# Eight key evictions of an attention block move from VectorE to ScalarE and GpSimd

## The chip, the cores and the metric

The kernel runs on one core of a Trainium2 chip. A core has a matrix engine (TensorE, PE in the profile), a vector engine (VectorE, DVE), an activation engine (ScalarE, ACT), a general engine (GpSimd, POOL), an engine that here only issues DMAs (SyncE, SP), an on-chip memory SBUF of 128 partitions, and the accumulator memory PSUM in eight banks, which PE writes and DVE and ACT read. Each engine works through its own queue in order; across engines, an instruction waits on semaphores that others increment. The metric is the device time of one execution in microseconds (us), the median over runs.

## The reference

The input is 64 signals of 750 samples. Each is cut into 10 overlapping patches of 128 samples, so there are 640 tokens, 10 to a signal.

```
h = patches @ W.T + b                                  # 640 tokens x 512
h = h + attn(layernorm(h))                             # differential attention, causal, within the 10 tokens of a signal
h = h + ffn(layernorm(h))

attn(x): q, k, v = x @ wq.T, x @ wk.T, x @ wv.T        # q, k: 1024 wide, v: 512
         16 score maps of 64 columns, softmax each; map[head] - lambda * map[head + 8]
         out = map @ v; RMS norm over groups of 8; * (1 - L_INIT); @ wo.T
ffn(x):  square(relu(x @ T(w_fc).T)) @ T(w_proj).T     # T: weights made ternary by a threshold on their mean magnitude
```

## The kernel before

The patch projection is folded into the weights of q, k and v ahead of time (PE, lines 895 to 913), so that q, k and v come straight from the patches: a folded weight mh + ml times the patches ph + pl, in three products that are summed (the fourth, ml times pl, is left out). The layer norm's row scale enters late. For a token it is one number; `r_b` holds it for all tokens, the same row in each partition.

The tokens form 11 groups g of 60 tokens (`NG`, `GTOK`); the first half is groups 0 to 5 (360 tokens), the second half groups 6 to 10 (300 columns). The list `uses` (line 259) holds the products in order: the 16 q and k products of the first half, each 128 output rows, alternating q, k, q, k; three value products; then the same 16 for the second half, u = n_first to n_second - 1, and three more value products. Each product goes into one of three PSUM banks (`ring`), and `project` (L915) lets a product start only when the one three places before it is evicted. ACT evicts q products with the bias into `qt` (L458). DVE evicts k products into `kt` in one operation that adds the bias and multiplies by `r_b` (L673), and value products into `v` (L676).

All 16 products of the second half, and the value products behind them, are spread over the loop on the score groups: `fill` says which of them PE issues, and the evicting engines evict, in which group. For g = 0 to 5 these are 2, 3, 3, 2, 3 and 3 products; among them one k product for g = 0, 1, 3 and 4, and two for g = 2 and 5. The values follow one each for g = 6, 7 and 8.

In the loop, group g runs as follows. PE sums a mask and 16 small q-by-k products into a score bank (`scores`, L952), then issues its share of `fill`, then transposes or applies older groups. DVE takes the row maximum (L691, `mx`) and subtracts it (L694, `e`), evicts its share of `fill`, and then does the row sums of the group before (L699 to L701: `ssum`, `sinv`, `ratio`). ACT does the exponential of `e` (L467), evicts its share, and puts in passes over the feed-forward weights (L423 signs, L426 magnitudes). POOL combines the two softmax maps of a group once `ratio` is there (`combine`, L364 and L366), into `a`, which PE transposes (L973); ACT evicts that (L473, `ats`) and PE applies it to the values (`apply`, L977). The scores of g = 0 and g = 6 wait until all q and k of their half are evicted. SP loads wo into the place of `mt` (whose last column holds the biases), and so waits until the last q and k are evicted (L303, L304).

Of the kernel before, what the change touches and what calls it, by code (L numbers as in the profile page):

```python
# [35 lines left out]
ALU = mybir.AluOpType  # L36
# [11 lines left out]
GTOK = 6 * NPATCH  # L48
GP = 64
NG = -(-TOK // GTOK)  # L50
NT = -(-NG // 2)
TOKG = NG * GTOK
NPAIR = 2 * NH // 2
# [14 lines left out]
HALF_G = (6, NG - 6)  # L68
# [12 lines left out]
def audio_block(nc, xT, w_pos, w_col, b, lam, wqkv, wo, w_fc, w_proj, out):  # L81
    with ExitStack() as ctx:
        def at(name, shape, dtype, offset):
            return nc.alloc_sbuf_tensor_at(name, shape, dtype, offset=offset)

        def sem(name):
            return ctx.enter_context(nc.semaphore(name))
# [4 lines left out]
        def region(size):  # L92
            start = top[0]
            top[0] += (size + 31) // 32 * 32
            return start
# [7 lines left out]
        r_b = at("r_b", [P, TOKG], F32, region(4 * TOKG))  # L103
# [46 lines left out]
        qt = at("qt", [P, NPAIR, TOKG], F32, rqd)  # L150
# [9 lines left out]
        kt = at("kt", [P, NPAIR, TOKG], F32, rkt)  # L160
# [47 lines left out]
        ring = bank[5:8]  # L208
# [23 lines left out]
        dg_rdy, rb_mm, rb_rdy, rk_rdy = sem("dg_rdy"), sem("rb_mm"), sem("rb_rdy"), sem("rk_rdy")  # L232
        dv_rdy, cv_mm, cv_rdy = sem("dv_rdy"), sem("cv_mm"), sem("cv_rdy")
        ring_mm = sem("ring_mm")
        q_ev = sem("q_ev")
        kv_ev = sem("kv_ev")
        s_mm, d_rdy, e_rdy, rat_rdy, a_rdy = sem("s_mm"), sem("d_rdy"), sem("e_rdy"), sem("rat_rdy"), sem("a_rdy")
        at_mm, at_rdy, av_mm, on_rdy = sem("at_mm"), sem("at_rdy"), sem("av_mm"), sem("on_rdy")
# [20 lines left out]
        uses = [("qk", 0, c) for c in QK_ORDER] + [("v", T, 0) for T in range(3)]  # L259
# [5 lines left out]
        fill = [n_first + (n_second - n_first) * i // HALF_G[0] for i in range(HALF_G[0] + 1)]  # L265
        fill += range(n_second + 1, n_uses + 1)
        fill += [n_uses] * (NG + 1 - len(fill))

        def is_q(u):
            return uses[u][0] == "qk" and uses[u][2] < NPAIR  # L270

        def evacuated(u):

            n = sum(is_q(w) for w in range(u + 1))
            return (q_ev, n) if is_q(u) else (kv_ev, u + 1 - n)

        def groups(half):
            return (0, HALF_G[0]) if half == 0 else (HALF_G[0], NG)
# [10 lines left out]
        @block.sync  # L289
        def _(sp):  # L290
            sp.dma_start(wpos[:, :, :], w_pos).then_inc(ld_wpos, 16)
            sp.dma_start(pt[:, :], xT).then_inc(ld_x, 16)
            sp.dma_start(wcol[:, :], w_col).then_inc(ld_wcol, 16)
            sp.dma_start(wqkv_s[:, 0, :, :], wqkv[0]).then_inc(ld_qkv[0], 16)
            sp.dma_start(b_b[:, :], b.partition_broadcast(P)).then_inc(ld_b, 16)
            for f in range(1, NPC):
                sp.dma_start(wqkv_s[:, f, :, :], wqkv[f]).then_inc(ld_qkv[f], 16)
            sp.dma_start(lamt[:, :, :, :], lam.partition_broadcast(P)).then_inc(ld_lam, 16)
            sp.wait_ge(fold_mm, NPC // 2)
            sp.dma_start(fc_raw[:, :, :], w_fc).then_inc(ld_fc, 16)  # L300
            sp.wait_ge(fold_mm, NPC)
            sp.dma_start(proj_raw[:, :, :], w_proj).then_inc(ld_proj, 16)
            sp.wait_ge(q_ev, 2 * NPAIR)  # L303
            sp.wait_ge(*evacuated(n_second - 1))  # L304
            sp.dma_start(wo_s[:, :, :], wo).then_inc(ld_wo, 16)
            for n, (i, d0, d1) in enumerate(OUT_PIECES):
                sp.wait_ge(o_rdy, n + 1)
                sp.dma_start(out[i][:, d0:d1], orow[n % 2][:, 0:d1 - d0]).then_inc(st_out[n % 2], 16)
            for n in range(2):
                sp.wait_ge(st_out[n], 16 * len(range(n, len(OUT_PIECES), 2)))  # L310
# [3 lines left out]
        def _(pool):  # L314
            n = [0]

            def link(ins):
                n[0] += 1
                ins.then_inc(pchain, 1)
                pool.wait_ge(pchain, n[0])  # L320
# [37 lines left out]
            def combine(g):  # L358
                T, i = divmod(g, 2)
                eg, ag = e[g % 3], a[T % 2]  # L360
                if T >= 2 and i == 0:
                    pool.wait_ge(at_mm, T - 1)
                pool.wait_ge(rat_rdy, g + 1)
                link(pool.tensor_tensor(eg[:, NHP:, :], eg[:, NHP:, :],  # L364
                                        ratio[:, g % 3, :].unsqueeze(2).to_broadcast([P, NHP, GP]), ALU.mult))
                pool.tensor_tensor(ag[:, :, i, :], eg[:, NHP:, :], eg[:, 0:NHP, :], ALU.add).then_inc(a_rdy, 1)  # L366
# [9 lines left out]
            def wo_lo(k):  # L376
                pool.wait_ge(woh_rdy, k + 1)
                pool.tensor_tensor(wo_l[:, k, :], wo_s[:, k, :], wo_h[k][:, :].bitcast(F32),
                                   ALU.subtract).then_inc(wol_rdy, 1)

            for g in range(NG):
                combine(g)
                if g == 7:
                    wo_lo(0)
# [18 lines left out]
        def _(act):  # L403
# [48 lines left out]
            def evacuate(u0, u1):  # L452
                for u in range(u0, u1):
                    if is_q(u):
                        _, half, c = uses[u]
                        g0, g1 = groups(half)
                        act.wait_ge(ring_mm, u + 1)
                        act.activation(qt[:, c, g0 * GTOK:g1 * GTOK], ring[u % 3][:, 0:(g1 - g0) * GTOK],  # L458
                                       ACT.Identity, bias=mt[:, c, P:FW]).then_inc(q_ev, 1)

            evacuate(0, 3)
            m_hi(NPC - 1)
            evacuate(3, n_first)

            def exps(g):
# [62 lines left out]
            for g in range(NG):  # L528
                if g == NG - 1:
                    scale_keys(3)  # L530
                    wo_hi(2)
                    wo_hi(3)
                exps(g)
                if g in (4, 6, 8):
                    scale_keys((g - 4) // 2)
                evacuate(fill[g], fill[g + 1])
                if g >= 5 and g % 2 == 1:
                    output((g - 5) // 2)
                if g in (1, 3, 6):
                    sign_fc({1: 1, 3: 2, 6: 3}[g])  # L540
                if g in (0, 2, 5, 7):
                    abs_fc({0: 0, 2: 1, 5: 2, 7: 3}[g])
                if g == 8:
                    act.wait_ge(ring_mm, n_uses)
                    wo_hi(0)
                    wo_hi(1)
# [29 lines left out]
            for k in range(2 * HC):  # L576
                half, c = divmod(k, HC)
# [293 lines left out]
        def _(pe):  # L871
            def mm(o, l, r, start, stop):
                return pe.matmul(o, l, r, start=start, stop=stop, skip_group_check=True)  # L873
# [78 lines left out]
            def scores(g):  # L952
                if g in (0, HALF_G[0]):
                    u = (2 * NPAIR if g == 0 else n_second) - 1
                    nq = sum(is_q(w) for w in range(u + 1))
                    pe.wait_ge(q_ev, nq)
                    pe.wait_ge(kv_ev, u + 1 - nq)
                if g >= 2:
                    pe.wait_ge(d_rdy, g - 1)
                mm(s_acc[g % 2], ident_b[:, :], mask[:, :, :].rearrange("p c k -> p (c k)"), True, False)  # L960
                t = slice(g * GTOK, (g + 1) * GTOK)
                for c in range(NPAIR):
                    for r0 in (0, GP):
                        last = mm(s_acc[g % 2][r0:r0 + GTOK, c * GP:c * GP + GTOK], qt[r0:r0 + GP, c, t],
                                  kt[r0:r0 + GP, c, t], False, c == NPAIR - 1)
                last.then_inc(s_mm, 1)
# [60 lines left out]
            for g in range(NG):  # L1027
                scores(g)
                project(fill[g], fill[g + 1])
                if g >= 4 and g % 2 == 0:  # L1030
                    transpose_a((g - 4) // 2)
                if g >= 5 and g % 2 == 1:
                    if g == 9:
                        pe.wait_ge(*evacuated(n_uses - 1))
                        keep_busy(4)
                    apply((g - 5) // 2)
# [32 lines left out]
            for half in range(2):  # L1069
                t0, t1 = FFN_TILES[half]  # L1070
                pe.wait_ge(ztl_rdy, t1 - 1 if half == 0 else t1)
                for c in range(HC):
                    u = half * HC + c
# [64 lines left out]
```

## Time and profile before

| | before |
|---|---|
| median of 2 runs, us | 170.12 (169.48 and 170.76) |
| profiled execution, its time, us | 170.94 |
| its span, first to last instruction, us | 169.2 |
| mean granted TensorE clock, share of full | 0.98 |
| PE busy, share of span | 87% |
| DVE busy | 72% |
| ACT busy | 52% |
| POOL busy | 36% |
| k evictions on DVE (L673) | 16, 8.7 us |
| q evictions on ACT (L458) | 16, 8.2 us |

The profile is one execution. Busy shares are means over stages with different limits: the folding of the weights, the projections, the attention loop (some 46 to 82 us of the span), the output projection and the two feed-forward products. The engine that is busiest over the span need not be the one that a stage waits for; the chain of waits and the rows of a stage say that.

### The profile page before, as it was taken

How to read it: one execution, taken by the hardware profiler on the slowest of the kernel's cores; microseconds unless marked ns; L12 is line 12 of the kernel's file. 1: busy time of each engine (PE TensorE's matmuls, PEld its weight loads, DVE VectorE, ACT ScalarE, POOL GpSimd, SP SyncE). 2: the span in 40 equal slices, each digit the busy share in tenths (PEclk: the TensorE clock that was granted, in tenths of full speed). 3: DMA queues.
4: the chain of work that ended last, by engine and by line, in shares of the span. 5: the costliest groups of instructions: out<-in, count | busy, mean ns of one | idle time of the engine just before them, and what ended most of it. 6: DMA issues, size and time to landing. Idle time of an engine off the chain costs nothing.

```text
span 169.2 us, 3364 instructions
## 1 busy us (share of the span) xinstructions
PE 146.4 (87%) x1313; PEld 113.2 (67%) x1319; DVE 121.6 (72%) x244; ACT 87.1 (52%) x195; POOL 61.2 (36%) x78
## 2 busy tenths in 40 slices
PE   1799999999999889988864999388999497999993
PEld 1449999978888767777753888276566374544472
DVE  0159873556879998999999998983879999821121
ACT  3100343563249768796895778186897455500000
POOL 6700000000003453348446599960557566400000
PEclk9999999999999999999999699959999999999999
DMA  5999749278000005100000000000000000011111
GB/s 167 238 394 413 300 126 407 87 266 355 5 4 0 4 2 190 62 4 0 4 0 2 2 0 4 0 0 0 0 4 2 0 0 0 4 62 62 62 62 62
DMA packets 3471, 14.18 MB, mean 84 GB/s; under 512 B 512, under 2 KB 768, under 8 KB 3072
## 3 DMA queue, kind: packets, MB, share of 16 engines
q1 hardware_dynamic: 3456, 13.98, 22.6%
q8 instruction: 10, 0.16, 0.4%
q14 instruction: 5, 0.04, 0.1%
HBM read 12.67 MB, written 1.31 MB: 83 GB/s over the span
## 4 chain that ended last, share of the span: by engine, by line
PE 49%; DVE 38%; ACT 5%; issue 3%; DMA 3%; POOL 1%; SPq 0%; DVEq 0%; POOLq 0%; ACTq 0%
PE bank L873 31%; PE o_ps L873 14%; DVE gl L844 5%; DVE e L694 4%; DVE mx L691 4%; DVE qproj L686 4%; DVE ssum L699 3%; DMA wcol<-w_col 3%; DVE ms L707 2%; DVE wo_l L733 2%; DVE lshift L770 2%; PE bank L1013 1%; DVE kt L673 1%; DVE lx L763 1%; DVE bnst L758 1%
## 5 line engine op out<-in xcount | busy, mean ns | idle before, releaser
L364 POOL TENSOR_TENSOR e<-e,ratio 128x256 f32<-128x256 f32 x11 | 6.7, 612 | 60.8 <-DVE ratio L701 60.7
L873 PE MATMUL bank<-zth,qfc 128*128 128x256 f16 (+2 forms) x84 | 22.3, 294 | 4.2 <-DVE ztl L751 2.1
L399 POOL TENSOR_TENSOR squ<-rel 128x384 f32<-128x384 f32 (+1 forms) x20 | 17.8, 890 | 16.6 <-ACT rel L582 9.8
L873 PE MATMUL bank<-ztl,qfc 128*128 128x256 f16 (+2 forms) x84 | 22.3, 293 | 0.0
L873 PE MATMUL o_ps<-qproj,gh 128*128 128x512 f16 (+1 forms) x60 | 19.6, 344 | 0.0
L873 PE MATMUL o_ps<-qproj,gl 128*128 128x512 f16 (+1 forms) x60 | 19.5, 343 | 0.0
L873 PE MATMUL bank<-wc,wqkv_s 128*128 128x129 f32 x160 | 19.3, 274 | 0.0
L873 PEld LDWEIGHTS bank<-wc,wqkv_s 128*128 128x128 f32 x160 | 18.7, 191 | 0.6 <-issue 0.5
L844 DVE TENSOR_TENSOR gl<-squ,gh 128x384 f16<-128x384 f32 (+1 forms) x20 | 16.7, 833 | 2.5 <-ACT gh L526 2.5
L436 ACT ACTIVATE mt<-bank 128x258 f32<-128x258 f32 x10 | 3.9, 386 | 20.7 <-PE bank L873 20.7
L866 DVE SCALAR_TENSOR_TENSOR orow<-o_ps,sout,h 128x512 f32<-128x512 f32 (+1 forms) x6 | 4.0, 662 | 14.6 <-PE o_ps L873 14.6
L873 PEld LDWEIGHTS bank<-zth,qfc 128*128 128x128 f16 x84 | 8.2, 98 | 9.0 <-ACT rel L582 3.7
L526 ACT ACTIVATE gh<-squ 128x384 f16<-128x384 f32 (+1 forms) x20 | 9.4, 468 | 8.3 <-POOL squ L399 8.3
L467 ACT ACTIVATE e<-e,rq 128x512 f32<-128x512 f32 x11 | 7.9, 721 | 10.8 <-DVE e L694 10.8
L873 PE MATMUL bank<-kt,qt 64*60 64x60 f32 x352 | 12.0, 218 | 1.2 <-issue 1.2
L873 PE MATMUL bank<-ph,mh 128*128 128x360 f32 (+1 forms) x32 | 11.6, 363 | 1.5 <-ACT qt L458 1.1
L873 PEld LDWEIGHTS bank<-kt,qt 64*60 64x60 f32 x352 | 10.5, 131 | 2.8 <-issue 2.8
L373 POOL TENSOR_TENSOR on<-on,ny 128x512 f32<-128x512 f32 (+1 forms) x6 | 8.8, 1495 | 5.8 <-DVE ny L728 5.8
L673 DVE SCALAR_TENSOR_TENSOR kt<-bank,mt,r_b 128x360 f32<-128x360 f32 (+1 forms) x16 | 8.7, 556 | 2.9 <-PE bank L873 2.8
L458 ACT ACTIVATE qt<-bank,mt 128x360 f32<-128x360 f32 (+1 forms) x16 | 8.2, 528 | 4.5 <-PE bank L873 4.5
L873 PE MATMUL bank<-pl,mh 128*128 128x360 f32 (+1 forms) x32 | 10.0, 314 | 0.0
L873 PE MATMUL bank<-ph,ml 128*128 128x360 f32 (+1 forms) x32 | 10.0, 313 | 0.0
(151 smaller groups left out, 352.4 us busy)
## 6 DMA issues: line engine op xcount, KB each, us to landing
wqkv_s<-wqkv SPq DMA_DIRECT2D x10, 512.0 KB, 10.6
fc_raw<-w_fc SPq DMA_DIRECT2D x1, 2560.0 KB, 9.2
proj_raw<-w_proj SPq DMA_DIRECT2D x1, 2560.0 KB, 10.4
wo_s<-wo SPq DMA_DIRECT2D x1, 1024.0 KB, 4.8
out<-orow SPq DMA_DIRECT2D x4, 256.0 KB, 2.0
pt<-xT SPq DMA_DIRECT2D x1, 320.0 KB, 3.1
wpos<-w_pos SPq DMA_DIRECT2D x1, 258.0 KB, 2.8
wcol<-w_col SPq DMA_DIRECT2D x1, 256.0 KB, 4.9
```

The lines of the kernel that those rows point to most:

```text
L364: link(pool.tensor_tensor(eg[:, NHP:, :], eg[:, NHP:, :], ratio[:, g % 3, :].unsqueeze(2).to_broadcast([P, NHP, GP]), ALU.mult))
L373: pool.tensor_tensor(w, w, y.unsqueeze(2).to_broadcast([P, 32 * n_gp, RMSW]), ALU.mult).then_inc(on2_rdy, 1)
L399: pool.tensor_tensor(squ[k % 2][:, 0:n_tok], r_, r_, ALU.mult).then_inc(squ_rdy, 1)
L458: act.activation(qt[:, c, g0 * GTOK:g1 * GTOK], ring[u % 3][:, 0:(g1 - g0) * GTOK], ACT.Identity, bias=mt[:, c, P:FW]).then_inc(q_ev, 1)
L467: act.activation(e[g % 3][:, :, :], e[g % 3][:, :, :], ACT.Exp, scale=rq8[:, g:g + 1]).then_inc(e_rdy, 1)
L526: act.activation(gh[:, c, t0 * P:t1 * P], squ[k % 2][:, 0:(t1 - t0) * P], ACT.Copy).then_inc(gh_rdy, 1)
L673: dve.scalar_tensor_tensor(kt[:, c - NPAIR, t0:t1], ring[u % 3][:, 0:t1 - t0], mt[:, c, P:FW], r_b[:, t0:t1], ALU.add, ALU.mult).then_inc( ...
L686: return dve.scalar_tensor_tensor(q, w, thr[:, k:k + 1], q, ALU.is_gt, ALU.mult)
L691: link(dve.tensor_reduce(mx[:, g % 2, :], s3, AX.X, ALU.max))
L694: dve.tensor_tensor(e[g % 3][:, :, :], s3, mx[:, g % 2, :].unsqueeze(2).to_broadcast([P, NPAIR, GP]), ALU.subtract).then_inc(d_rdy, 1)
L844: dve.tensor_tensor(gl[:, c, t0 * P:t1 * P], squ[k % 2][:, 0:(t1 - t0) * P], gh[:, c, t0 * P:t1 * P], ALU.subtract).then_inc(gl_rdy, 1)
L873: return pe.matmul(o, l, r, start=start, stop=stop, skip_group_check=True)
```

## The change

The second half's eight k products are evicted by ACT, in the order of `uses`, with the bias alone, by the instruction that evicts q; then POOL multiplies them in place by `r_b`. For this they count as q (`is_q`), so that DVE skips them and their semaphore is ACT's. POOL's multiplies stand in its queue ahead of the combine of the same group. The scores of g = 6 wait for all eight of them (`ks_rdy`), and SP's load of wo for the 24 evictions that ACT now does.

```diff
+        ks_rdy = sem("ks_rdy")
...
+        def is_late_k(u):
+            return uses[u][0] == "qk" and uses[u][2] >= NPAIR and uses[u][1] == 1
+
         def is_q(u):
-            return uses[u][0] == "qk" and uses[u][2] < NPAIR
+            return uses[u][0] == "qk" and uses[u][2] < NPAIR or is_late_k(u)
...
-            sp.wait_ge(q_ev, 2 * NPAIR)
+            sp.wait_ge(q_ev, 3 * NPAIR)
...
+            def scale_late_k(u0, u1):
+                for u in range(u0, u1):
+                    if is_late_k(u):
+                        c = uses[u][2] - NPAIR
+                        late = slice(HALF_G[0] * GTOK, NG * GTOK)
+                        pool.wait_ge(*evacuated(u))
+                        pool.tensor_tensor(kt[:, c, late], kt[:, c, late], r_b[:, late], ALU.mult).then_inc(ks_rdy, 1)
+
+            pool.wait_ge(rb_rdy, 1)
             for g in range(NG):
+                scale_late_k(fill[g], fill[g + 1])
                 combine(g)
...
-                        act.activation(qt[:, c, g0 * GTOK:g1 * GTOK], ring[u % 3][:, 0:(g1 - g0) * GTOK],
+                        to = qt[:, c, g0 * GTOK:g1 * GTOK] if c < NPAIR else kt[:, c - NPAIR, g0 * GTOK:g1 * GTOK]
+                        act.activation(to, ring[u % 3][:, 0:(g1 - g0) * GTOK],
                                        ACT.Identity, bias=mt[:, c, P:FW]).then_inc(q_ev, 1)
...
                     pe.wait_ge(kv_ev, u + 1 - nq)
+                    if g > 0:
+                        pe.wait_ge(ks_rdy, NPAIR)
```

In the kernel after the change the lines that matter have moved: the combine is L368 and L370, POOL's multiply L391, the magnitudes L440, the exponential L482, the evictions L473, and the products on PE L888. The wait that is named behind a row is the semaphore; `rat_rdy` counts DVE's ratios, `q_ev` ACT's evictions, `ring_mm` PE's ring products.

POOL, from the combine of g = 3 to that of g = 5, before:

```order
L364 TENSOR_TENSOR e_132<-e_132,ratio 128x256 [waits rat_rdy]
L366 TENSOR_TENSOR a_136<-e_132 128x4x64 [waits pchain]
L364 TENSOR_TENSOR e_133<-e_133,ratio 128x256 [waits rat_rdy,at_mm]
L366 TENSOR_TENSOR a_135<-e_133 128x4x64 [waits pchain]
L364 TENSOR_TENSOR e_134<-e_134,ratio 128x256 [waits rat_rdy]
L366 TENSOR_TENSOR a_135<-e_134 128x4x64 [waits pchain]
```

and of the change:

```order
L368 TENSOR_TENSOR e_132<-e_132,ratio 128x256 [waits rat_rdy]
L370 TENSOR_TENSOR a_136<-e_132 128x4x64 [waits pchain]
L391 TENSOR_TENSOR kt<-kt,r_b 128x300 [waits q_ev]
L368 TENSOR_TENSOR e_133<-e_133,ratio 128x256 [waits rat_rdy,at_mm]
L370 TENSOR_TENSOR a_135<-e_133 128x4x64 [waits pchain]
L391 TENSOR_TENSOR kt<-kt,r_b 128x300 [waits q_ev] x2
L368 TENSOR_TENSOR e_134<-e_134,ratio 128x256 [waits rat_rdy]
L370 TENSOR_TENSOR a_135<-e_134 128x4x64 [waits pchain]
```

The last two multiplies stand behind the combine of g = 4 and ahead of that of g = 5.

ACT, from the exponential of g = 4 to that of g = 6, of the change (`ats` is the eviction of a transposed map, `osq` and `on` those of an applied one):

```order
L482 ACTIVATE e_133<-e_133,rq_71 128x512 [waits d_rdy,achain]
L488 ACTIVATE ats_137<-bank,rk 128x512 [waits at_mm]
L473 ACTIVATE qt<-bank,mt 128x300 [waits ring_mm]
L473 ACTIVATE kt<-bank,mt 128x300 [waits ring_mm]
L473 ACTIVATE qt<-bank,mt 128x300 [waits ring_mm]
L482 ACTIVATE e_134<-e_134,rq_71 128x512 [waits d_rdy]
L473 ACTIVATE kt<-bank,mt 128x300 [waits ring_mm]
L473 ACTIVATE qt<-bank,mt 128x300 [waits ring_mm]
L473 ACTIVATE kt<-bank,mt 128x300 [waits ring_mm]
L497 ACTIVATE osq_139<-o_ps 128x512 [waits av_mm]
L498 ACTIVATE on<-o_ps 128x512
L440 ACTIVATE fc_raw,part<-fc_raw 128x1280
```

The three rows that write `kt` are new; the others stood in this order before.

## Rows read from the trace of the kernel before

**Rows 1.** the page's fourth part: the chain that ended last, shares by engine

```profile
PE 49%; DVE 38%; ACT 5%; issue 3%; DMA 3%; POOL 1%; SPq 0%; DVEq 0%; POOLq 0%; ACTq 0%
```

**Rows 2.** the chain of waits, 49 to 66 us: start, us, what.

```profile
49.65 0.70 DVE mx L691
...
57.21 0.44 DVE kt L673
...
60.16 0.72 ACT e L467
...
61.91 1.51 PE bank L873 x9
```

**Rows 3.** stretches: us, then busy us (count) of PE, PEld, DVE, ACT, POOL; PEclk, DMA, GB/s.

```profile
61.51:65.72 4.21, 3.56 (x74) 3.28 (x76) 3.36 (x9) 3.22 (x7) 1.85 (x3) 1.00 0.14 19
65.72:92.90 27.18, 21.42 (x357) 18.01 (x359) 26.34 (x56) 21.35 (x43) 14.04 (x18) 1.00 0.09 38
```

**Rows 4.** instructions of DVE in order of time: start, us, engine, line, what, [idle before].

```profile
58.66 0.69 DVE L691 TENSOR_REDUCE mx<-bank 128x8 f32<-128x512 f32 x1
...
61.51 0.68 DVE L691 TENSOR_REDUCE mx<-bank 128x8 f32<-128x512 f32 x1
...
65.72 0.69 DVE L691 TENSOR_REDUCE mx<-bank 128x8 f32<-128x512 f32 x1 [0.64 <-PE bank L873]
```

**Rows 5.** instructions of ACT in order of time, groups 0 and 1, and the wo copies.

```profile
48.90 0.72 ACT L467 ACTIVATE e<-e,rq 128x512 f32<-128x512 f32 x1 [4.82 <-DVE e L694]
49.52 0.49 ACT L458 ACTIVATE qt<-bank,mt 128x300 f32<-128x300 f32 x1
49.92 1.26 ACT L426 ACTIVATE fc_raw<-fc_raw 128x1280 f32<-128x1280 f32 x1
...
51.17 0.71 ACT L467 ACTIVATE e<-e,rq 128x512 f32<-128x512 f32 x1
...
52.57 1.27 ACT L423 ACTIVATE qfc<-fc_raw 128x1280 f16<-128x1280 f32 x1
...
74.98 1.14 ACT L487 ACTIVATE wo_h<-wo_s 128x512 fp32r<-128x512 f32 x2
```

**Rows 6.** instructions of PE in order of time, 59 to 66 us.

```profile
59.36 0.60 PE L973 MATMUL bank<-ident,a 128*128 128x128 f32 x4
59.80 0.38 PE L873 MATMUL bank<-mask,ident_b 128*128 128x512 bf16 x1
60.10 1.09 PE L873 MATMUL bank<-kt,qt 64*60 64x60 f32 x32
...
63.35 0.97 PE L873 MATMUL o_ps<-v,ats 60*64 60x64 f32 x32
64.58 1.09 PE L873 MATMUL bank<-kt,qt 64*60 64x60 f32 x32 [0.25 <-issue]
```

**Rows 7.** instructions of POOL in order of time, one combine.

```profile
61.67 0.61 POOL L364 TENSOR_TENSOR e<-e,ratio 128x256 f32<-128x256 f32 x1 [1.44 <-DVE ratio L701]
62.36 0.73 POOL L366 TENSOR_TENSOR a<-e 128x256 f32<-128x256 f32 x1
```

**Rows 8.** groups of POOL instructions by shape: count, busy, mean ns, idle before.

```profile
L399 POOL TENSOR_TENSOR squ<-rel 128x384 f32<-128x384 f32 x10 | 10.1, 1015 | 11.7 <-ACT rel L582 8.9 <-DVE gl L844 2.8
...
L378 POOL TENSOR_TENSOR wo_l<-wo_s,wo_h 128x512 fp32r<-128x512 f32 x1 | 1.3, 1277 | 0.0
```

**Rows 9.** instructions of PE in order of time, around its idle time at 107 us.

```profile
107.00 0.39 PE L873 MATMUL bank<-wo_h,otl 128*128 128x512 f32 x1
110.53 1.97 PE L1013 MATMUL bank<-ident,z 128*128 128x128 f32 x8 [3.14 <-ACT z L514]
```

**Rows 10.** stretches, columns as in group 3, after that idle time.

```profile
110.00:111.00 1.00, 0.47 (x2) 0.47 (x3) 0.93 (x3) 1.00 (x2) 0.92 (x2) 0.50 0.00 0
113.00:114.00 1.00, 1.00 (x5) 0.77 (x5) 0.99 (x2) 1.00 (x3) 0.00 (x0) 0.80 0.00 0
```

**Rows 11.** the DMA queue's issue of the wo load.

```profile
64.09 0.33 SPq L305 DMA_DIRECT2D wo_s<-wo  x1
```

## The prediction

> **What bounds the kernel now.** I read the shares of the chain of waits first: PE holds 49% of the chain and DVE 38% [rows 1]. Shares do not say where, so next I followed the chain in order of time through the stretch that the change touches, the attention loop with its score groups g = 0 to 10. From the row maximum of g = 1 at 49.65 the chain runs on DVE and passes through a key eviction in most groups (0.44 us of the chain at 57.21). At 60.16 it leaves DVE for ACT and at 61.91 for PE: the last group with projections, g = 5, already waits for ring evictions of ACT [rows 2]. The stretch table then shows the two halves around g = 6: DVE idles 0.85 us of the 4.21 between 61.51 and 65.72, and from 65.72 to 92.90 it is busy 26.34 of 27.18 us [rows 3]. So whatever delays the maximum of g = 6 at 65.72 delays the rest of the program by as much, since nothing on DVE behind it has slack; and whatever DVE saves ahead of it counts only if that maximum comes earlier.
>
> **What the change takes off DVE.** Eight key evictions go, one in g = 0, 1, 3 and 4 and two in g = 2 and 5. Each held the chain 0.44 us [rows 2]. Between the maximum of g = 1 (49.65) and that of g = 5 (61.51 [rows 4]) lie five of them, 2.20 us. On DVE alone the maximum of g = 5 could come at 61.51 - 2.20 = 59.31.
>
> **What it puts on ACT.** The same eight evictions, now as the 128x300 form that the queries use. One row of ACT shows how it fills: the exponential starts at 48.90, the eviction at 49.52, the sum of magnitudes at 49.92, the next exponential at 51.17 [rows 5]. So an exponential takes 0.62 us of the queue, an eviction 0.40, the magnitudes 1.25, and the signs 1.27 by their own duration (52.57). With the added evictions the groups sum to:
> g = 0: 0.62 + 2 x 0.40 + 1.25 = 2.67, so the exponential of g = 1 starts at 48.90 + 2.67 = 51.57;
> g = 1: 0.62 + 3 x 0.40 + 1.27 = 3.09, to 54.66;
> g = 2: 0.62 + 3 x 0.40 + 1.25 = 3.07, to 57.73;
> g = 3: 0.62 + 2 x 0.40 + 1.27 = 2.69, to 60.42, where it stands at 60.16 before [rows 2].
> ACT has no idle time left through these four groups and becomes the pace. PE feels it because the ring has three banks: the last product of g = 4 reuses the bank of the key product of g = 3, evicted second after 57.73, thus done at 57.73 + 0.62 + 0.40 + 0.49 = 59.24. Then follow on PE that product (0.41 as three passes lie in the trace), the transposes (59.36 to 59.80, 0.44) and the scores of g = 5 (59.80 to 61.19, 1.39 [rows 6]). That gives 59.24 + 0.04 + 0.41 + 0.44 + 1.39 = 61.52, and 0.13 for two wake-ups and the end of the last pass, 61.65. The maximum of g = 5 thus comes at about 61.65 against 61.51: DVE's 2.20 us are all spent in waiting for PE, and 0.1 us is lost. This is term one, **+0.1**; I bound it at -0.6 and +0.6, half of one group's ACT excess on each side.
>
> **What it puts on POOL, and the wait.** Eight in-place multiplies of 128x300. No row has that shape. The nearest are the combine's first operation, 0.61 for 256 elements [rows 7], 1.02 for 384 beside a busy DVE and 1.28 for 512 [rows 8]. Between 256 and 512 the slope is 0.67 us for 256 elements, so 300 come to 0.61 + 0.12 = 0.73; I take 0.75, with 0.61 and 1.02 as ends.
> The Trainium skill's GPSIMD Engine Reference, section "Elementwise — side-by-side cycle accounting", calls DVE 1.96 times as fast at an elementwise operation of two tensors, a rule against this very move; by it the multiply would take 1.96 x 0.44 = 0.86, an estimate, and the sum would be 0.22 larger. No row here has one operation on both engines to test it.
> For g = 0 to 4 the multiplies delay nobody: no score group before g = 6 reads these keys, and POOL has time between two combines (it idles 1.44 us ahead of the one at 61.67 [rows 7]). In g = 5 they stand in the way. POOL's order has the two last multiplies behind the combine of g = 4, that combine needs DVE's ratio of g = 4, and DVE computes that ratio only after the subtraction of g = 5. PE's scores of g = 6 now wait for the eighth multiply. So from the maximum of g = 5:
> to the start of the combine of the group before: 61.67 - 58.66 = 3.01 in the rows, less the 0.44 key eviction that is gone, 2.57 [rows 4, 7];
> the combine: 61.67 to 63.09, 1.42 [rows 7];
> two multiplies, 1.50, and a wake-up of PE, 0.10;
> the scores, from the mask product to the last pass: 59.80 to 61.19, 1.39, and 0.05 to DVE [rows 6].
> Sum 7.03 us, to the maximum of g = 6. Before it is 65.72 - 61.51 = 4.21 [rows 4]. Term two is **+2.8** (with both ends of the multiply +2.5 to +3.4). What was late before, the evictions of g = 5 on ACT, is not the last any more: 61.65 + 1.42 for maximum and subtraction, 0.62 and three evictions end by 65.0, before the combine ends at 61.65 + 2.57 + 1.42 = 65.64.
>
> **What the wait does to PE's clock.** PE's apply ends at 64.32 before [rows 6] and will end about there; its next work is the scores of g = 6 at 61.65 + 5.59 = 67.24. That is some 3 us with nothing in it, while the queue behind it (the projections of the values, the transposes, the apply) waits too. The trace has one twin: PE ends at 107.39, idles 3.14 us, and starts again at 110.53 with eight transposes that take 1.97 us, where four took 0.60 [rows 6, 9]; the granted clock there is 0.50, the 1.2 GHz level, and by 113 to 114 it is back on its way to 2.4 GHz (0.80) [rows 10]. At 1.2 GHz the 32 small passes of the scores, 1.09 us, would take up to twice that. Term three is +1.1 if the drop covers them whole and 0 if there is none; I take **+0.9**. In the group behind, DVE is the chain again, and I take the rest of the slow stretch as covered by it.
>
> **Small parts.** SP now waits for all 24 evictions of ACT before it issues the load of wo at 64.09 [rows 11]; the first copy that reads it stands at 74.98 [rows 5], and ten microseconds cover a delay of one. The one-off wait of POOL on the row scales is long satisfied. In the half of the tokens that is evicted first, nothing changes.
>
> **Sum.** 0.1 + 2.8 + 0.9 = +3.8. The profiled execution took 170.94 us with a span of 169.2, 0.82 above the median of 170.12, which I take as the level: on it 173.9 us, on the profiled execution 174.7.
>
> **Rivals.**
> (a) The forecast: 173.9, own range 173.3 to 175.0. Chance 0.62.
> (b) PE's clock holds, since the gap is shorter than I work out: 170.12 + 2.9 = 173.0. For it speaks that the gap is only as long as the one twin; against it the 0.50 after 3.14 us. Chance 0.23.
> (c) Not slower: ACT's added evictions find room because PE runs the ring ahead, and DVE's 2.20 us arrive whole at the maximum of g = 5. Then -2.2 + 2.8 = +0.6 without the clock, 170.7. It is decided by whether PE's scores of g = 5 end by 59.3. For it: DVE is the chain up to 60.16. Against it: the ACT sums above, which leave no gap, and PE already waiting for ACT at 61.91. Chance 0.05.
> (d) POOL is dearer and the clock falls for long: multiplies at 1.02 (+0.5), scores at half speed (+1.1), and half of what the scores of g = 7 then lose, no longer covered (1.39 / 2, +0.7): 0.1 + 2.8 + 0.5 + 1.1 + 0.7 = +5.2, 175.3. For it: every large POOL row taken beside a busy DVE is longer than the line through the others. Against it: DVE waits while the two last multiplies run. Chance 0.10.
>
> **Range and chances.** 171.8 to 175.8 takes in (a), (b) and (d) and leaves (c) out. 2%, about what a measurement of this kernel can tell from no change, is 3.4 us, 173.5. The lower fifth of (a), four fifths of (b) and all of (c) lie under it, and with 0.02 of (c)'s chance put to faster: slower 0.64, within 0.34, faster 0.02.
>
> **What would show it.** In the changed kernel: DVE without a gap of its own but waiting for PE in g = 2 to 5, the maximum of g = 5 near 61.6; ACT busy without a break from 48.9 to 60.4; on POOL two multiplies behind the combine of g = 4, each about 0.75; PE idle for some 3 us before the scores of g = 6 with the releaser POOL; a granted clock of 0.50 behind it; the maximum of g = 6 3 to 4 us after 65.72, and all that follows moved by the same amount. The prediction is wrong if the maximum of g = 5 comes at 60.5 or earlier, if PE waits for ACT and not POOL there, or if the delay of g = 6 is made good before 92.9.

## The result: slower, 1.025 times the kernel before

The changed kernel takes 175.39 us in the median (173.71 to 177.81), the kernel before 170.94 us over the runs beside it: 4.45 us more, ratio 1.0253 with a 95% interval of 1.0201 to 1.0305. The forecast was slower, 173.9 with a range of 171.8 to 175.8, on the level of 170.12 that two runs gave; on 170.94 the same sum is 174.7.

| | changed kernel | kernel before |
|---|---|---|
| profiled execution, its time, us | 177.81 | 170.94 |
| its span, us | 176.0 | 169.2 |
| mean granted TensorE clock | 0.961 | 0.98 |
| PE, DVE, ACT, POOL busy | 85%, 68%, 51%, 38% | 87%, 72%, 52%, 36% |

The ratio leaves out disturbed executions, and the profiled one of the changed kernel is such a one, so its whole span is not compared; the loop's own times below are, and a second profile (e9) stands beside it.

**DVE**, instructions in order of time: the row maxima of the groups g = 1, 5, 6, 7 and 8, and the ratio of g = 4 (before: [rows 2, 4]).

```profile
50.29 0.69 DVE L706 TENSOR_REDUCE mx<-bank 128x8 f32<-128x512 f32 x1 [0.79 <-PE bank L888]
...
62.36 0.69 DVE L706 TENSOR_REDUCE mx<-bank 128x8 f32<-128x512 f32 x1 [0.98 <-PE bank L888]
...
64.64 0.22 DVE L716 SCALAR_TENSOR_TENSOR ratio<-ssum,neglam,sinv 128x4 f32<-128x4 f32 x1
70.66 0.69 DVE L706 TENSOR_REDUCE mx<-bank 128x8 f32<-128x512 f32 x1 [5.79 <-PE bank L888]
...
74.78 0.69 DVE L706 TENSOR_REDUCE mx<-bank 128x8 f32<-128x512 f32 x1 [0.18 <-PE bank L888]
...
77.91 0.69 DVE L706 TENSOR_REDUCE mx<-bank 128x8 f32<-128x512 f32 x1
```

From the maximum of g = 1 to that of g = 5 it is 12.07 us (11.86 before): the five evictions that are gone gained nothing. From g = 5 to g = 6 it is 8.30 us, where 4.21 stood, and DVE idles 5.79 of them.

**ACT and POOL**, in order of time: ACT's exponentials of g = 0 and g = 4 and its last late key; POOL's combine of g = 4 and the two multiplies behind it (before: [rows 5, 7]); and the group of all eight multiplies by shape.

```profile
49.54 0.72 ACT L482 ACTIVATE e<-e,rq 128x512 f32<-128x512 f32 x1 [4.82 <-DVE e L709]
...
61.09 0.72 ACT L482 ACTIVATE e<-e,rq 128x512 f32<-128x512 f32 x1
...
65.23 0.51 ACT L473 ACTIVATE kt<-bank,mt 128x300 f32<-128x300 f32 x1
```

```profile
65.01 0.61 POOL L368 TENSOR_TENSOR e<-e,ratio 128x256 f32<-128x256 f32 x1 [0.92 <-DVE ratio L716]
65.70 0.73 POOL L370 TENSOR_TENSOR a<-e 128x256 f32<-128x256 f32 x1
66.38 1.60 POOL L391 TENSOR_TENSOR kt<-kt,r_b 128x300 f32<-128x300 f32 x2
```

```profile
L391 POOL TENSOR_TENSOR kt<-kt,r_b 128x300 f32<-128x300 f32 x8 | 6.5, 824 | 43.9 <-ACT kt L473 43.9
```

ACT's exponential of g = 4 starts 11.55 us after that of g = 0, 11.52 by the sums of the prediction, and ACT has no row of idle time between them. The last late key is evicted at 65.74; POOL is then in the combine, and the two multiplies run from 66.38 to 67.98.

**The chain of waits** of the changed kernel says the same (start, us, what):

```profile
49.54 0.72 ACT e L482
...
59.09 0.41 ACT qt L473
...
66.43 1.56 POOL kt L391 x2
```

From 49.54 to 59.51 it lies on ACT, where it lay on DVE before [rows 2]; ahead of g = 6 it passes through POOL's combine and its two multiplies.

**PE**, in order of time from the scores of g = 5 to those of g = 6, with the weight load (PEld) of the mask product, whose own row is missing from this trace; the waits of the stretch (who waited for whom: total, times, longest), and one-us stretches (columns as in [rows 3]; the seventh number is the granted clock) (before: [rows 6, 10]).

```profile
61.22 1.09 PE L888 MATMUL bank<-kt,qt 64*60 64x60 f32 x32
...
64.28 0.97 PE L888 MATMUL o_ps<-v,ats 60*64 60x64 f32 x32
68.20 0.10 PEld L888 LDWEIGHTS bank<-mask,ident_b 128*128 128x128 bf16 x1 [3.09 <-issue]
68.75 1.86 PE L888 MATMUL bank<-kt,qt 64*60 64x60 f32 x32 [3.50 <-POOL kt L391]
```

```profile
PE bank L888 <- POOL kt L391: 3.5, 1, 3.5
```

```profile
66.00:67.00 1.00, 0.00 (x0) 0.00 (x0) 0.00 (x0) 1.00 (x3) 1.00 (x2) 1.00 0.37 57
67.00:68.00 1.00, 0.00 (x0) 0.00 (x0) 0.00 (x0) 0.96 (x2) 0.98 (x2) 0.57 0.54 188
68.00:69.00 1.00, 0.25 (x5) 0.36 (x7) 0.00 (x0) 0.00 (x0) 0.00 (x0) 0.50 1.00 426
72.00:73.00 1.00, 1.00 (x6) 0.77 (x4) 0.85 (x3) 0.72 (x1) 0.00 (x0) 0.50 0.00 0
74.00:75.00 1.00, 1.00 (x28) 0.89 (x25) 0.82 (x2) 0.92 (x1) 0.84 (x2) 1.00 0.00 0
```

The apply ends at 65.25 and the mask product's weights are loaded at 68.20, so PE stands empty for some 3 us (the 3.50 in the row and in the waits counts the unseen mask product with it). The 32 score passes start at 68.75, released by POOL, and take 1.86 us at a granted clock of 0.50 (1.2 GHz), where they took 1.09. The clock fell while PE was still idle, between 67 and 68, and is back at 1.00 by 74. So the place of the wait and its releaser are those forecast. From the maximum of g = 8 to the first row that writes `otl` it is 19.68 us before and 19.70 after: what the loop lost is not made good behind it.

### The profile page after: what moved, and what is told of

Its sections match the earlier page's. It is cut to its first block, busy times and chain, and to the rows that moved or that the text cites. A ratio compares the mean times of both kernels' runs of the same rounds, so it can differ in the third digit from the quotient of the medians.

```text
span 176.0 us, 3373 instructions
## 1 busy us (share of the span) xinstructions
PE 150.1 (85%) x1313; PEld 114.9 (65%) x1319; DVE 119.0 (68%) x236; ACT 90.4 (51%) x203; POOL 67.6 (38%) x86
## 4 chain that ended last, share of the span: by engine, by line
PE 47%; DVE 35%; ACT 9%; issue 3%; DMA 3%; POOL 2%; SPq 0%; DVEq 0%; POOLq 0%
PE bank L888 29%; PE o_ps L888 14%; DVE gl L859 5%; DVE qproj L701 3%; DMA wcol<-w_col 3%; DVE otl L757 2%; DVE qfc L701 2%; DVE e L709 2%; DVE mx L706 2%; DVE ssum L714 2%; DVE bnst L773 2%; DVE ms L722 2%; DVE wo_l L748 2%; ACT e L482 2%; ACT qt L473 1%
## 5 line engine op out<-in xcount | busy, mean ns | idle before, releaser
L888 PE MATMUL bank<-zth,qfc 128*128 128x256 f16 (+2 forms) x84 | 22.3, 294 | 4.2 <-DVE ztl L766 2.1
L391 POOL TENSOR_TENSOR kt<-kt,r_b 128x300 f32<-128x300 f32 x8 | 6.5, 824 | 43.9 <-ACT kt L473 43.9
L888 PE MATMUL bank<-ztl,qfc 128*128 128x256 f16 (+2 forms) x84 | 22.3, 293 | 0.0
L888 PE MATMUL o_ps<-qproj,gh 128*128 128x512 f16 (+1 forms) x60 | 19.6, 343 | 0.0
L888 PE MATMUL o_ps<-qproj,gl 128*128 128x512 f16 (+1 forms) x60 | 19.5, 344 | 0.0
L888 PE MATMUL bank<-wc,wqkv_s 128*128 128x129 f32 x160 | 19.3, 274 | 0.0
L888 PEld LDWEIGHTS bank<-wc,wqkv_s 128*128 128x128 f32 x160 | 18.7, 191 | 0.6 <-issue 0.5
L888 PE MATMUL bank<-kt,qt 64*60 64x60 f32 x352 | 13.0, 228 | 4.5 <-POOL kt L391 3.5
L482 ACT ACTIVATE e<-e,rq 128x512 f32<-128x512 f32 x11 | 7.9, 721 | 12.7 <-DVE e L709 12.5
L888 PEld LDWEIGHTS bank<-zth,qfc 128*128 128x128 f16 x84 | 8.3, 99 | 9.0 <-ACT rel L597 3.7
L706 DVE TENSOR_REDUCE mx<-bank 128x8 f32<-128x512 f32 x11 | 7.6, 690 | 9.4 <-PE bank L888 9.4
L888 PEld LDWEIGHTS bank<-kt,qt 64*60 64x60 f32 x352 | 11.5, 142 | 3.3 <-issue 3.3
L888 PE MATMUL bank<-ph,mh 128*128 128x360 f32 (+1 forms) x32 | 11.6, 362 | 1.7 <-ACT qt L473 0.8
L368 POOL TENSOR_TENSOR e<-e,ratio 128x256 f32<-128x256 f32 x11 | 6.7, 613 | 16.2 <-DVE ratio L716 16.0
L473 ACT ACTIVATE qt<-bank,mt 128x360 f32<-128x360 f32 (+1 forms) x16 | 8.5, 533 | 4.5 <-PE bank L888 4.5
L888 PE MATMUL bank<-pl,mh 128*128 128x360 f32 (+1 forms) x32 | 10.0, 314 | 0.0
```

Source lines behind the costliest of these rows:

```text
L368: link(pool.tensor_tensor(eg[:, NHP:, :], eg[:, NHP:, :], ratio[:, g % 3, :].unsqueeze(2).to_broadcast([P, NHP, GP]), ALU.mult))
L391: pool.tensor_tensor(kt[:, c, late], kt[:, c, late], r_b[:, late], ALU.mult).then_inc(ks_rdy, 1)
L473: act.activation(to, ring[u % 3][:, 0:(g1 - g0) * GTOK], ACT.Identity, bias=mt[:, c, P:FW]).then_inc(q_ev, 1)
L482: act.activation(e[g % 3][:, :, :], e[g % 3][:, :, :], ACT.Exp, scale=rq8[:, g:g + 1]).then_inc(e_rdy, 1)
L706: link(dve.tensor_reduce(mx[:, g % 2, :], s3, AX.X, ALU.max))
```

## The experiments

The theory on record: ACT's queue paces groups 0 to 4, so DVE's freed time is spent waiting; the two last multiplies stand in POOL's queue behind the combine of g = 4 and hold back the scores of g = 6; PE's clock falls in the gap. The rivals: POOL's multiplies slow DVE wherever they run; ACT's evictions alone are the loss; the clock costs nothing.

This table holds the distances between DVE's row maxima (start to start, us) in the profile of each run, the ratio to the kernel before, and its interval.

| run | g 1 to 5 | g 5 to 6 | g 6 to 8 | g 1 to 8 | ratio (95%) |
|---|---|---|---|---|---|
| before | 11.86 | 4.21 | 6.62 | 22.69 | 1 |
| changed | 12.07 | 8.30 | 7.25 | 27.62 | 1.0253 (1.0201 to 1.0305) |
| e9, changed again | 12.06 | 7.69 | 6.90 | 26.65 | 1.0353 (1.0115 to 1.0591) |
| e1, six keys | 12.08 | 4.27 | 6.63 | 22.98 | 1.0089 (1.0022 to 1.0155) |
| e2, multiplies first | 12.09 | 6.95 | 6.65 | 25.69 | 1.0157 (1.0075 to 1.0239) |
| e3, 20 dummies | 12.08 | 8.82 | 6.63 | 27.53 | 1.0237 (1.0166 to 1.0308) |
| e4, no multiplies | 12.09 | 4.89 | 6.63 | 23.61 | 1.0092 (1.0035 to 1.0150) |
| e5, 12 dummies | 12.08 | 7.34 | 6.63 | 26.05 | 1.0182 (1.0008 to 1.0356) |
| e6, passes early | 11.84 | 4.22 | 6.62 | 22.68 | 1.0092 (1.0037 to 1.0147) |
| e7, six keys, passes early | 10.96 | 4.41 | 6.62 | 21.99 | 1.0007 (0.9963 to 1.0051) |
| e8, three keys | 11.14 | 4.29 | 6.62 | 22.05 | 0.9967 (0.9904 to 1.0031) |
| e10, six keys, four passes early | 11.13 | 4.37 | 6.63 | 22.13 | 0.9960 (0.9839 to 1.0080) |

Where the clock stays at 1.00, the loop repeats to a few hundredths of a us; the totals do not. The maximum of g = 1 alone comes at 50.29 us in one profile of the changed kernel and at 48.63 in the other. e6 has the loop of the kernel before to 0.01 us and still a ratio of 1.0092, so ratios within 1% of one another are not told apart here, and below it the loop's times decide.

### e1: the two keys of g = 5 stay with DVE

```diff
         def is_late_k(u):
-            return uses[u][0] == "qk" and uses[u][2] >= NPAIR and uses[u][1] == 1
+            return uses[u][0] == "qk" and uses[u][2] >= NPAIR and uses[u][1] == 1 and u < fill[5]
...
-            sp.wait_ge(q_ev, 3 * NPAIR)
+            sp.wait_ge(q_ev, 3 * NPAIR - 2)
...
-                        pe.wait_ge(ks_rdy, NPAIR)
+                        pe.wait_ge(ks_rdy, NPAIR - 2)
```

> Only the six late keys of groups 0 to 4 move to ACT and POOL; the two of group 5 stay with DVE. Theory (the loss is the wait of the scores of g = 6 for the two last multiplies, and TensorE's clock behind it; ahead of g = 5 ACT paces and DVE's time is spent in waiting): the maximum of g = 6 comes within 0.3 us of its place in the kernel before, no slow clock between 60 and 80 us, total +0.1 us, ratio 1.000. Rival (POOL's multiplies hold up DVE or ACT wherever they run, by a shared port): six of eight remain, so three quarters of the loss, +3 us, ratio 1.018.

The maxima of g = 5 and g = 6, DVE in order of time:

```profile
60.31 0.69 DVE L706 TENSOR_REDUCE mx<-bank 128x8 f32<-128x512 f32 x1 [0.98 <-PE bank L888]
...
64.58 0.69 DVE L706 TENSOR_REDUCE mx<-bank 128x8 f32<-128x512 f32 x1 [0.64 <-PE bank L888]
```

4.27 us between them, 4.21 before: the whole delay ahead of g = 6 is gone with the two last multiplies, though six still run on POOL. The rival, three quarters of the loss, would have left 3 us. What stays is the 0.2 us ahead of g = 5, as in the changed kernel. The ratio of 1.0089 lies above the 1.000 that was expected and below the rival's 1.018; in the loop only 0.29 us of it is to be found (22.98 against 22.69).

### e2: the last multiplies ahead of the combine

```diff
             for g in range(NG):
-                scale_late_k(fill[g], fill[g + 1])
+                if g <= 4:
+                    scale_late_k(fill[g], fill[g + 1])
+                if g == 4:
+                    scale_late_k(fill[5], fill[6])
                 combine(g)
```

> All eight keys moved, but the two last multiplies stand ahead of the combine of g = 4 in POOL's queue. Theory: PE's gap ahead of the scores of g = 6 shortens by some 0.9 to 1.4 us to about 2.1 us, the maximum of g = 6 follows that of g = 5 after 6.1 us at a full clock (7.0 in the changed kernel without the clock, 8.3 measured); total +2.2 us, ratio 1.013, and some 0.5 to 1.1 more if the clock still falls. Rival (the order on POOL does not matter, ACT's three evictions end last): no change against the changed kernel, ratio 1.025.

POOL's multiplies, PE's apply and the scores behind it in order of time, and a one-us stretch:

```profile
64.66 1.62 POOL L391 TENSOR_TENSOR kt<-kt,r_b 128x300 f32<-128x300 f32 x2 [0.92 <-ACT kt L476]
```

```profile
63.92 0.98 PE L891 MATMUL o_ps<-v,ats 60*64 60x64 f32 x32
66.54 0.59 PE L891 MATMUL bank<-mask,ident_b 128*128 128x512 bf16 x1 [1.65 <-POOL kt L391]
67.05 1.86 PE L891 MATMUL bank<-kt,qt 64*60 64x60 f32 x32
```

```profile
67.00:68.00 1.00, 1.00 (x19) 0.95 (x20) 0.00 (x0) 0.61 (x2) 0.66 (x1) 0.50 0.75 287
```

The multiplies run from 64.66 to 66.28, with no combine ahead of them. PE's gap is 1.65 us long, and the clock falls all the same to 0.50: the 32 passes take 1.86 us. With that, g = 5 to g = 6 takes 6.95 us: 0.74 to 1.35 less than in the two profiles of the changed kernel. The order on POOL counts. The expected 6.1 us at a full clock did not come about, because the clock fell at a gap half as long as the one I knew: that costs 0.77 us more for the passes and, with 0.59 for 0.38 us [rows 6], 0.21 for the mask product. The 6.95 lies within the 0.5 to 1.1 us more that were expected for that case. Less these 0.98 us the distance would be 5.97, an estimate; that is 1.37 below the 7.34 of e5 at a full clock, the length of one combine.

### e3 and e5: dummy products in PE's gap

```diff
             for g in range(NG):
+                if g == HALF_G[0]:
+                    for _ in range(20):
+                        mm(bank[2][:, 0:P], ones[:, :], mean_w[:, :], True, True)
                 scores(g)
```

> The changed kernel with 20 dummy products of 128x128 on PE ahead of the scores of g = 6, into a bank that is free there; they run in the gap. Theory: the granted clock stays at 1.00, the 32 passes of the scores take 1.09 us and not 1.86, the wake-up of 0.76 us shrinks, and the time from the maximum of g = 5 to that of g = 6 falls from 8.3 to about 7.0 us, with 0.5 us more in g = 7; total 1.3 to 1.8 us under the changed kernel, ratio to before 1.016. Rival (the clock costs nothing because DVE covers it): ratio 1.025.

PE in order of time:

```profile
63.44 4.73 PE L888 MATMUL bank<-mean_w,ones 128*128 128x128 f32 x40
68.00 0.38 PE L888 MATMUL bank<-mask,ident_b 128*128 128x512 bf16 x1
68.31 1.09 PE L888 MATMUL bank<-kt,qt 64*60 64x60 f32 x32
```

The clock held at 1.00 and the 32 passes took 1.09 us, but I had sized the dummies wrongly: each product is two passes in the trace, 40 in 4.73 us, and PE came out of them at 68.0 while the multiplies had ended at 66.27. So the distance to g = 6 grew to 8.82, and the total says nothing about the clock. Hence e5, the same with `range(12)`:

> The changed kernel with 12 dummy products on PE ahead of the scores of g = 6, where 20 ran 1.7 us past the end of the multiplies: 40 passes took 4.73 us, so 24 take 2.8, and the gap is 2.9 to 3.5 us. Theory: the granted clock stays at 1.00, the scores' 32 passes take 1.09 us, and the time from the maximum of g = 5 to that of g = 6 is 7.0 to 7.2 us in place of 8.3; ratio to before 1.017. Rival (the clock costs nothing): 8.3 us and 1.025.

PE in order of time, a stretch, and DVE's maxima of g = 5 and 6:

```profile
62.56 2.94 PE L888 MATMUL bank<-mean_w,ones 128*128 128x128 f32 x24
65.95 1.09 PE L888 MATMUL bank<-kt,qt 64*60 64x60 f32 x32 [0.45 <-issue]
```

```profile
66.00:67.00 1.00, 1.00 (x33) 0.94 (x33) 0.00 (x0) 0.00 (x0) 0.00 (x0) 1.00 1.00 426
```

```profile
59.75 0.69 DVE L706 TENSOR_REDUCE mx<-bank 128x8 f32<-128x512 f32 x1 [0.99 <-PE bank L888]
...
67.09 0.69 DVE L706 TENSOR_REDUCE mx<-bank 128x8 f32<-128x512 f32 x1 [4.83 <-PE bank L888]
```

With the same wait and a clock of 1.00, g = 5 to g = 6 takes 7.34 us and g = 6 to 8 takes 6.63, as in the kernel before (6.62). The dummies delay nothing: the mask product's weights are loaded 0.22 us behind the end of the multiplies (65.39 to 65.61), as in the changed kernel (67.98 to 68.20). Nor does the load of wo, which now falls on the scores (DMA share 1.00 in this stretch): the passes take 1.09 us beside it. That divides the loss: the wait alone costs 7.34 - 4.21 = 3.13 us. The clock costs the rest, in the first profile 8.30 - 7.34 = 0.96 ahead of g = 6 and 7.25 - 6.63 = 0.62 behind it. The ratio, 1.0182, lies at the theory's 1.017, but its interval holds the rival's too; the rows decide.

### e4: no multiplies at all

```diff
-                scale_late_k(fill[g], fill[g + 1])
...
-                    if g > 0:
-                        pe.wait_ge(ks_rdy, NPAIR)
```

> ACT evicts all eight late keys with the bias, and nobody multiplies them by the row scale: that part of the computation is left out, and so are POOL's multiplies and PE's wait for them. Theory: what is left is ACT's three evictions in a row in g = 5; the maximum of g = 6 comes some 0.9 us later than before, the gap of PE is below 1 us and its clock stays at 1.00; total +0.9 us, ratio 1.005. Rival (ACT's evictions alone are the loss): ratio above 1.015.

PE in order of time, and a stretch:

```profile
63.57 0.98 PE L887 MATMUL o_ps<-v,ats 60*64 60x64 f32 x32
65.10 0.39 PE L887 MATMUL bank<-mask,ident_b 128*128 128x512 bf16 x1 [0.55 <-ACT kt L472]
65.42 1.09 PE L887 MATMUL bank<-kt,qt 64*60 64x60 f32 x32
```

```profile
65.00:66.00 1.00, 0.90 (x21) 0.68 (x23) 0.00 (x0) 1.00 (x4) 0.73 (x1) 1.00 0.00 0
```

ACT's three evictions in a row hold PE back by 0.55 us, in a gap behind which the clock stays at 1.00. From g = 1 to g = 6 it is 16.98 us, 0.91 above the 16.07 before, as expected. The rival, that ACT's evictions alone are the loss, fails: up to g = 8 they cost 0.92 us, where the changed kernel loses 4.93. From g = 1 to g = 5 it is 12.09 us without a single multiply and 12.07 with five of them, so POOL does not slow DVE there. Ahead of g = 6 ACT's evictions alone cost 0.68 us (4.89 - 4.21), and POOL's step makes it 2.45 more (7.34 - 4.89). These are not two shares that could be saved one by one: in the changed kernel POOL is still in the combine when ACT's last eviction ends, so an earlier eviction would not start the multiplies earlier.

### e6, e7 and e10: ACT's other passes moved out of the way

```diff
             evacuate(3, n_first)
...
+            abs_fc(0)
+            sign_fc(1)
+            abs_fc(1)
             for g in range(NG):
...
-                if g in (1, 3, 6):
-                    sign_fc({1: 1, 3: 2, 6: 3}[g])
-                if g in (0, 2, 5, 7):
-                    abs_fc({0: 0, 2: 1, 5: 2, 7: 3}[g])
+                if g in (3, 6):
+                    sign_fc({3: 2, 6: 3}[g])
+                if g in (5, 7):
+                    abs_fc({5: 2, 7: 3}[g])
```

e6 is this edit to the kernel before, e7 the same with e1's six keys; e10 moves `sign_fc(2)` ahead of the loop as well.

> The kernel before, with three of ACT's passes over the feed-forward weights (magnitudes 0, signs 1, magnitudes 1) moved from groups 0 to 2 to ACT's idle time ahead of the loop. Control: DVE is the pace there, so ACT's relief alone gives little: the maximum of g = 1 to that of g = 6 stays at 16.1 us within 0.3, ratio 1.000. Rival (ACT was the pace before the change as well): 1 us less, ratio 0.994.

> Six keys moved (groups 0 to 4), and the same three passes of ACT moved ahead of the loop. Theory (ACT's queue is what spends DVE's freed time): the maximum of g = 1 to that of g = 6 falls from 16.35 us with six keys alone to 15.0, the total 1.1 us under the kernel before, ratio 0.994. Rival (PE or DVE paces, ACT does not): 16.3 us and 1.002.

DVE's maxima of g = 5 and 6 in e7, and three pieces of its chain of waits (start, us, what):

```profile
58.64 0.69 DVE L709 TENSOR_REDUCE mx<-bank 128x8 f32<-128x512 f32 x1
...
63.05 0.69 DVE L709 TENSOR_REDUCE mx<-bank 128x8 f32<-128x512 f32 x1 [0.64 <-PE bank L891]
```

```profile
46.98 2.20 PE bank L891 x33
...
49.34 3.83 PE bank L891 x74
...
53.19 0.70 DVE mx L709
```

Without the change ACT's relief brings nothing (e6: 11.84 for 11.86 us), so ACT was not the pace before; by the chain it was DVE [rows 2]. With six keys moved it brings 1.12 us from g = 1 to g = 5 (e7: 10.96 for 12.08). Only together do they let DVE's freed time through: in the changed kernel ACT is the pace of these groups. Yet of the 2.2 us that DVE no longer spends, 0.9 come through; the chain of e7 lies on PE almost without a break from 46.98 to 53.17, and from the maximum of g = 3 at 53.19 on DVE again, but for 0.48 us to which the chain gives no releaser. DVE has no row of idle time from there to the maximum of g = 5. So PE's products are next, and then DVE itself.

> Six keys moved as in the run with six keys and three passes ahead of the loop, and the fourth pass of ACT (signs 2, from group 3) ahead of the loop too. Theory: with three passes moved, one wait of PE for ACT was left in g = 4; if ACT still paces there, the maximum of g = 1 to that of g = 6 falls from 15.37 to some 15.0 us, ratio 0.995. Rival (PE's own work is the pace by then): 15.3 to 15.4 us.

15.50 us from g = 1 to g = 6 and not 15.0: near the rival. From g = 2 to g = 5 it is 8.14 us, 8.16 in e7, so a fourth pass brings nothing more there. (The 0.17 us that e10 takes longer from g = 1 to g = 5 lie ahead of g = 2: the fourth pass runs to 49.79, and the first exponential starts behind it at 49.83, where its input is ready at 49.61.) As in e7 the chain lies on PE up to the maximum of g = 3 and then on DVE, so the rival's pace, PE, holds for the first half only.

### e8: only the three keys that ACT has room for

```diff
         def is_late_k(u):
-            return uses[u][0] == "qk" and uses[u][2] >= NPAIR and uses[u][1] == 1
+            return uses[u][0] == "qk" and uses[u][2] >= NPAIR and uses[u][1] == 1 and n_first + 6 < u < fill[5]
...
-            sp.wait_ge(q_ev, 3 * NPAIR)
+            sp.wait_ge(q_ev, 2 * NPAIR + 3)
...
-                        pe.wait_ge(ks_rdy, NPAIR)
+                        pe.wait_ge(ks_rdy, 3)
```

> Only three keys moved, one each in groups 2, 3 and 4, where ACT idled 0.18 to 0.86 us before. Theory: ACT has room for one eviction a group there, so DVE's time comes through in part; the maximum of g = 1 to that of g = 6 falls from 16.07 to 15.3 us, ratio 0.995. Rival (any key on ACT costs as much as it frees): 16.1 to 16.3 us, ratio 1.001.

```profile
58.89 0.69 DVE L706 TENSOR_REDUCE mx<-bank 128x8 f32<-128x512 f32 x1 [0.53 <-PE bank L888]
...
63.18 0.69 DVE L706 TENSOR_REDUCE mx<-bank 128x8 f32<-128x512 f32 x1 [0.64 <-PE bank L888]
```

15.43 us from g = 1 to g = 6 against 16.07, near the 15.3 expected. Three keys already fill ACT's queue: the chain of e8 lies on ACT from 52.11 to 59.32. In the loop e7 and e8 are 0.6 to 0.7 us shorter than the kernel before; the ratios, 1.0007 and 0.9967, do not tell either from no change.

### e9: a second profile of the changed kernel

> The changed kernel once more, for a second profile of it. Theory: the loop repeats to 0.2 us, since its waits hang on instruction durations: 12.1 us from the maximum of g = 1 to that of g = 5, 8.3 to that of g = 6 with a granted clock of 0.50 behind PE's gap, and some 4.1 to that of g = 7. Rival (the first profile's slow clock was an accident of that execution): 7.3 us and 3.6 us at a full clock.

PE in order of time, with the weight load of the mask product, and one-us stretches:

```profile
62.62 0.97 PE L888 MATMUL o_ps<-v,ats 60*64 60x64 f32 x32
66.53 0.10 PEld L888 LDWEIGHTS bank<-mask,ident_b 128*128 128x128 bf16 x1 [3.07 <-issue]
66.87 1.47 PE L888 MATMUL bank<-kt,qt 64*60 64x60 f32 x32 [3.27 <-POOL kt L391]
```

```profile
66.00:67.00 1.00, 0.13 (x4) 0.23 (x7) 0.00 (x0) 0.29 (x2) 0.31 (x1) 1.00 0.81 344
67.00:68.00 1.00, 1.00 (x30) 1.00 (x31) 0.00 (x0) 0.00 (x0) 0.00 (x0) 0.69 1.04 442
69.00:70.00 1.00, 1.00 (x5) 0.70 (x4) 0.81 (x3) 0.17 (x1) 0.00 (x0) 0.50 0.00 0
71.00:72.00 1.00, 1.00 (x33) 0.95 (x32) 0.93 (x4) 1.00 (x2) 0.19 (x1) 1.00 0.00 0
```

Up to g = 5 it repeats to 0.01 us, and PE stands empty as long (63.59 to 66.53). The clock falls here too, but only part of the way into the score passes, and it is back at 1.00 by 71: the passes take 1.47 us and not 1.86, g = 5 to g = 6 is 7.69, and g = 6 to 8 6.90. So the expected 8.3 did not repeat and the rival's 7.3 did not come either: what the clock adds varies from one execution to the next. Against e5 it is 0.35 + 0.27 us here and 0.96 + 0.62 in the first profile.

## Why the prediction was right, and where it was not

- **Term one, DVE's time is lost to ACT's pace (+0.1).** Measured +0.21 in the changed kernel, and the same in e1 to e5. e6 and e7 show the cause: ACT's queue, not a loss on DVE. The exponential of g = 4 was worked out to 0.03 us.
- **Term two, the wait for POOL (+2.8).** Measured +3.13 at a full clock (e5). Of the steps, in the changed kernel, the time to the combine took 2.65 for 2.57 and the combine 1.37 for 1.42; the pair of multiplies took 1.60 for 1.50. The rest is the wake-up of PE, the mask product and the scores, 1.70 in e5 from the multiplies' end to the maximum, for 1.54. My 0.75 us for a multiply, from the line through [rows 7, 8], was low: the eight have a mean of 0.824. The Trainium skill's rule in its GPSIMD Engine Reference, section "Elementwise — side-by-side cycle accounting", led to 0.86, an estimate, and the trace's mean is nearer to it, while the pair, 1.60, lies between the 1.50 and the 1.72 that the two make of it.
- **Term three, the clock (+0.9).** The drop came as forecast, in both profiles. That 0.96 came close to 0.9 in the first is in part luck, as the second shows. Ahead of the maximum of g = 6 the drop cost 0.96 and 0.35 us. What failed is the step behind it, "I take the rest of the slow stretch as covered": from g = 6 to g = 8 another 0.62 and 0.27 us were lost, since the value products, transposes and scores of g = 7 stood on PE at half the clock; in the first profile DVE waited 0.18 us for those scores (the row at 74.78). Only rival (d) had such a part.
- **The condition of rival (b)** was wrong as well. I let the clock hold if the gap were shorter than worked out; in e2 a gap of 1.65 us was enough for the drop. In neither profile of the changed kernel did it hold.
- **Rival (c)**, DVE's time arriving whole, needed the scores of g = 5 to end by 59.3; they end at 62.31 (59.3 is 9.7 us behind the maximum of g = 1, 62.31 is 12.0). Even with ACT out of the way, e7 gives 0.90 of its 2.2 us.
- **The sum.** Up to g = 8 the loop lost 4.93 us in the first profile and 3.96 in the second, for +3.8; the medians differ by 4.45. Missing from the sum were 0.1 in term one, 0.3 in term two, and 0.27 to 0.62 of the clock behind g = 6. From the maximum of g = 1 that of g = 6 comes 4.30 and 3.68 us later than before; 3 to 4 was forecast. The median of 175.39 lies beside rival (d)'s 175.3, outside the 173.3 to 175.0 of the forecast's own line. That is no point for (d), whose multiplies at 1.02 us did not come: of the 1.47 us between the median and the forecast 0.82 are the level, 170.94 for 170.12, and 0.65 the change.

## What to carry to other kernels

Work taken off the busiest engine counts only if the engine that receives it has idle time in the same groups: count the receiver's queue group by group before moving anything, and move just the pieces that fit (three of eight here, for 0.64 us of the loop, too little to show in the total). If a new step feeds a barrier on PE, look at what stands ahead of it in its engine's queue: here the combine of an older group, which nobody was waiting for yet, stood between the last keys and the scores. And price a gap on TensorE twice, for its length and for the slow clock behind it.

## What the runs showed of the hardware

- TensorE's granted clock fell to 0.50 at gaps of some 3 us (changed, e9) and of 1.65 us (e2, one profile), and not at one of 0.55 us (e4). The place of the fall differed between two executions of one kernel, in the gap itself in one and within the score passes in the other; so did the length of the stretch at 0.50, some 7 and 3.5 us, and the price, 1.58 and 0.62 us up to g = 8.
- A dummy product of 128x128 in f32 takes two passes of PE, 0.12 us each at the full clock (40 in 4.73 us, 24 in 2.94).
- An f32 multiply of 128x300 on POOL takes 0.82 us in the mean; a second one right behind the first adds 0.77 (0.83 for one, 1.60 for two). Five of them between the maxima of g = 1 and g = 5 cost DVE nothing: 12.07 us with them, 12.09 without (e4).
